# Right projections of a two-layer graph attention: scattered by last edge and spread by a 0/1 matmul

**Profiler page.** The page is one execution under the profiler, slowest core; times in us unless marked ns, Lnnn a source line. Parts: engine busy times, 40 slices in busy tenths (PEclk is TensorE's granted clock), DMA queues, the critical chain, the costliest instruction groups (busy, mean ns, idle before and its releaser), DMA issues. The chain is left out here.

```text
span 7230.6 us, 118610 instructions
## 1 busy us (share of the span) xinstructions
PE 4435.3 (61%) x22840; PEld 3423.4 (47%) x22840; DVE 5044.1 (70%) x20374; ACT 3733.6 (52%) x10127; POOL 4495.0 (62%) x4199
## 2 busy tenths in 40 slices
PE   0455555559999996655556699999974444440000
PEld 0233333349999996111111599999972222220000
DVE  1566666658888887777777699999974444446666
ACT  0222222236666665777777699999972222222222
POOL 0687888844443445777777455555547777757776
PEclk9856666679999998676677799999985555555555
DMA  8544444446665566888888565555545555547777
GB/s 250 116 79 78 79 79 79 79 94 209 205 210 200 201 210 204 281 296 290 291 295 275 180 214 205 200 195 193 190 138 151 162 156 158 162 127 265 260 246 237
DMA packets 616102, 1363.06 MB, mean 189 GB/s; under 512 B 83324, under 2 KB 243085, under 8 KB 614968
## 3 DMA queue, kind: packets, MB, share of 16 engines
q1 hardware_dynamic: 377912, 808.02, 33.2%
q0 software_dynamic: 226672, 500.64, 27.3%
q10 hardware_dynamic: 11248, 51.91, 1.8%
HBM read 861.28 MB, written 622.49 MB: 205 GB/s over the span
## 5 line engine op out<-in xcount | busy, mean ns | idle before, releaser
L1830 PE MATMUL np_op<-np_w_part,np_hTa 128*128 128x258 f32 x6256 | 1045.1, 289 | 1.2 <-DVE np_hTb L1731 1.1
L1253 POOL DMA_INDIRECT ed_gr<-xr,ed_idx x784 | 843.2, 1076 | 239.1 <-issue 210.5
L1126 POOL TENSOR_TENSOR np_g<-np_lr 128x516 f32<-128x516 f32 x391 | 508.4, 1300 | 771.8 <-DVE np_own L1064 643.5
L1249 POOL DMA_INDIRECT ed_gl<-xl,ed_idx x784 | 846.5, 1080 | 226.7 <-issue 185.4
L1409 PE MATMUL ed_acc<-ed_v,ed_same 128*128 128x512 f32 x784 | 638.5, 910 | 444.7 <-ACT ed_out L1289 420.2
L1264 ACT ACTIVATE ed_ab<-ed_g 128x512 f32<-128x512 f32 (+1 forms) x784 | 409.2, 522 | 891.9 <-DVE ed_g L1309 891.7
L1830 PEld LDWEIGHTS np_op<-np_w_part,np_hTa 128*128 128x128 f32 x6256 | 859.4, 190 | 2.4 <-DVE np_hTb L1731 1.5
L1309 DVE TENSOR_TENSOR ed_g<-ed_gl,ed_gr 128x516 f32<-128x516 f32 (+1 forms) x784 | 435.7, 556 | 595.5 <-issue 435.8
L1409 PE MATMUL ed_acc<-ed_gl,ed_same 128*128 128x256 f32 x784 | 459.4, 690 | 538.8 <-ACT ed_out L1289 391.9
L1152 PE MATMUL np_lp<-np_w_part,np_hTa 128*128 128x344 f32 x3128 | 782.5, 333 | 0.2
L896 POOL DMA_INDIRECT x<-l_sums,l_sidx x392 | 627.4, 1601 | 161.3 <-issue 121.8
(11 more groups left out here) (255 smaller groups left out, 13129.5 us busy)
## 6 DMA issues: line engine op xcount, KB each, us to landing
oute<-ed_out SPq DMA_DIRECT2D x49, 2080.0 KB
xl<-np_lr SPq DMA_DIRECT2D x65, 1548.0 KB
xr<-np_lr SPq DMA_DIRECT2D x65, 1548.0 KB
np_l<-xl SPq DMA_DIRECT2D x65, 1536.0 KB
oute<-ed_out SPq DMA_DIRECT2D x49, 1032.0 KB
xl<-np_lr SPq DMA_DIRECT2D x65, 771.0 KB
xr<-np_lr SPq DMA_DIRECT2D x65, 771.0 KB
x<-in_x_dram SPq DMA_DIRECT2D x5, 10000.0 KB, 103.4
```

Of the source, the lines that this page charges most:

```text
L1126: nc.gpsimd.tensor_tensor(g[t.slot % 3][:], lr[S.q][:, j, 0:F + H], lr[S.q][:, j, F + H:2 * (F + H)], ALU.add).then_inc(s["g_ready"], 1)
L1249: pool.indirect_dma_start(gl[t.slot][:], None, xl, bass.IndirectOffsetOnAxis(idx[S.q][:, S.j, 0:1], 0), bounds_check=k["n"] - 1).then_inc( ...
L1253: pool.indirect_dma_start(gr[t.slot % 8][:], None, xr, bass.IndirectOffsetOnAxis(idx[S.q][:, S.j, 1:2], 0), bounds_check=k["n"] - 1).then_ ...
L1830: ins = nc.tensor.matmul(op[q][:, i, 0:G + 2], h[:, c * P:(c + 1) * P], w_parts[part][:, c, i, :], start=(n == 0), stop=(n == 3 * KC - 1))
```

**Timings so far.**

| | us |
|---|---|
| median of three runs | 7248.19 |
| the profiled execution's own time | 7232.3 |
| its span in the profile | 7230.6 |

**Reference program.**

```python
h = relu(layernorm(x))
x = x + segment_sum(edge_weight[:, None] * h[dst], src, N)      # stage l0, the sum is x1
h = relu(layernorm(x))
def gatv2_conv(x, src, dst, Wl, Wr, att, bias, heads, ch):
    xl, xr = x @ Wl, x @ Wr
    g = xl[src] + xr[dst]
    e = einsum('ehc,hc->eh', leaky_relu(g, 0.2), att)
    p = exp(e - segment_max(e, dst)[dst])
    alpha = p / segment_sum(p, dst)[dst]
    return segment_sum(alpha[:, :, None] * xl[src], dst) + bias
h = relu(gatv2_conv(h, src, dst, W1l, W1r, a1, b1, 4, 128))     # 512 wide
x = x + gatv2_conv(h, src, dst, W2l, W2r, a2, b2, 1, 256)       # 256 wide
```

**Patch.** The right projections are no longer stored by node. GpSimd scatters the row of each node, by indirect DMA, to the position of that node's last edge in a table `xe` with one row per edge; nodes without edges are skipped. `xe` is filled with zeros during `weighted_scatter`. A new stage `spread_last` fills the last row of each tile with the right row of the node that this row's edge points to. `edge_softmax` loads `xe` in whole tiles, four at a time, and spreads the rows over the edges by a matmul with a 0/1 matrix (`pick`) into PSUM, where VectorE reads them for the addition.

```diff
 # weighted_scatter
+            for n in range(T // G):
+                sp.wait_ge(s["sums_ready"], 4 * n + 1)
+                sp.dma_start(xe[n * G * P:(n + 1) * G * P, :].rearrange("(p j) w -> p j w", j=G),
+                             zeros[:].unsqueeze(1).to_broadcast([P, G, xe.shape[1]])).then_inc(cleared, 16)
...
+            pool.wait_ge(lastv_out, 16 * NC)
+            for c in range(NC):
+                pool.indirect_dma_start(k["lastpos"][:, c:c + 1], None, lastv.rearrange("(v o) -> v o", o=1),
+                                        bass.IndirectOffsetOnAxis(k["last_dst_i"][:, c:c + 1], 0),
+                                        bounds_check=lastv.shape[0] - 1).then_inc(lastpos_in, 16)
 # node_projections and node_hidden
+def row_scatters(nc, pool, at, scattered, rows, ready, at_ready, s, k, R, xe):
+
+    def stage(t):
+        S, w = Super(t), R.width(t)
+        wait_count(pool, scattered[S.q], 16 * J * S.u)
+        settle(pool, k["passed"]["pool"])
+        nc.gpsimd.tensor_copy(at[S.q][:, 0:w], k["lastidx"][:, bass.ds(S.start, w)]).then_inc(s[at_ready], 1)
+
+    def scatter(t):
+        S, j, p = Super(t), t.slot % J, (R.rest if R.tail(t) else P)
+        if j == 0:
+            pool.wait_ge(s[at_ready], S.n + 1)
+        for name in ready:
+            pool.wait_ge(s[name], t.n + 1)
+        settle(pool, k["passed"]["pool"])
+        pool.indirect_dma_start(xe, bass.IndirectOffsetOnAxis(at[S.q][0:p, j:j + 1], 0), rows(S, j)[0:p],
+                                None, bounds_check=k["t"] * P - 1, oob_is_err=False).then_inc(scattered[S.q], 16)
...
-                for i, table in enumerate((xl, xr)):
-                    ap, p = R.dram(table, t)
-                    settle(sp, k["passed"]["sp"])
-                    sp.dma_start(ap, lr[S.q][0:p, 0:w, i * (F + H):(i + 1) * (F + H)]).then_inc(stored[S.q], 16)
+                sp.dma_start(ap, lr[S.q][0:p, 0:w, 0:F + H]).then_inc(stored[S.q], 16)
...
-            pipeline(pool, R.tiles, UNROLL, [(19, add)], R.tiles - 1)
+            pipeline(pool, R.tiles, UNROLL, [(17, R.first(stage)), (19, scatter), (19, add)], R.tiles - 1)
...
-            pipeline(pool, R.tiles, UNROLL, [(0, R.first(stage)), (0, gather), (17, add)], R.tiles - 1)
+            pipeline(pool, R.tiles, UNROLL, [(0, R.first(stage)), (0, gather), (16, R.first(stage_rows)),
+                                             (17, scatter), (17, add)], R.tiles - 1)
+def spread_last(nc, k, name, xe):
...
+            for c in range(NC):
+                pool.indirect_dma_start(row[:, c, :], None, xe,
+                                        bass.IndirectOffsetOnAxis(k["lastpos"][:, c:c + 1], 0),
+                                        bounds_check=T * P - 1).then_inc(row_in, 16)
...
+                sp.dma_start(tiles[c * P:c * P + n, P - 1, :], row[0:n, c, :]).then_inc(stored, 16)
 # edge_softmax
+                sp.dma_start(xe_rows[c % 3][:].rearrange("p j b w -> p j (b w)"),
+                             xe[bass.ds(t.n * P, 4 * P), :].rearrange("(j p) w -> p j w", p=P)
+                             ).then_inc(xe_in[c % 3], 16)
...
-                pool.indirect_dma_start(gr[t.slot % 8][:], None, xr,
-                                        bass.IndirectOffsetOnAxis(idx[S.q][:, S.j, 1:2], 0),
-                                        bounds_check=k["n"] - 1).then_inc(gr_in[t.slot % 8], 16)
...
+            def choose(t):
...
+                wait_count(dve, s["spread_ready"], t.n - 2)
+                nc.vector.tensor_scalar(pick[t.slot % 3][:], rows[r][:, S.j * P:(S.j + 1) * P],
+                                        rk[r][:, S.j, 1:2], None, ALU.is_equal).then_inc(s["pick_ready"], 1)
...
-                nc.vector.tensor_tensor(g[t.slot % 3][:], gl[t.slot][:], gr[r][:], ALU.add).then_inc(s["g_ready"], 1)
+                nc.vector.tensor_tensor(g[t.slot % 3][:], gl[t.slot % U][:],
+                                        spread[t.slot % 2][:, :, 0:WB], ALU.add).then_inc(s["g_ready"], 1)
...
+            def expand(t):
...
+                wait_count(pe, s["g_ready"], t.n - 1)
+                for b in range(B):
+                    ins = nc.tensor.matmul(spread[t.slot % 2][:, b, 0:WB], pick[t.slot % 3][:],
+                                           xe_rows[c % 3][:, t.slot % 4, b, :], start=True, stop=True)
+                ins.then_inc(s["spread_ready"], 1)
```

More of the change, by code:

```diff
@@ L22 @@
 G = 8
-GROUP_UNROLL = 3 * G
+GROUP_UNROLL = 6 * G
 NC = 4
@@ L159, in __init__ @@
     def __init__(self, tile):
-        self.q, self.j, self.u = tile.slot // G, tile.slot % G, tile.u
-        self.n = tile.u * (GROUP_UNROLL // G) + self.q
+        r = tile.slot // G
+        self.q, self.j, self.u = r % 3, tile.slot % G, tile.u * 2 + r // 3
+        self.n = tile.u * 6 + r
         self.start = self.n * G
@@ L461, in edge_columns @@
         prv = [ph.sb(f"prv{c}", [P, 1]) for c in range(NC)]
-        begins = [ph.sb(f"begins{c}", [P, P]) for c in range(NC)]
+        begins = [ph.sb(f"begins{c}", [P, P + 1]) for c in range(NC)]
         flags = [ph.sb(f"flags{c}", [P, 3, P]) for c in range(NC)]
@@ L587, in _ @@
                              "hi": [k["li"][:, t0:t0 + rows, 3]],
-                             "rank": [k["rank"][:, t0:t0 + rows]]}[name]
+                             "rank": [k["rank"][:, t0:t0 + rows, 0]],
+                             "rank_last": [k["rank"][:, t0:t0 + rows, 1]]}[name]
                     for w in where:
@@ L677, in _ @@
             sp.wait_ge(lastv_in, 32)
+            sp.wait_ge(cleared, 16 * (T // G))
         @block.scalar
@@ L753, in _ @@
             nc.vector.memset(ones[:], 1.0)
+            nc.vector.memset(zeros[:], 0.0)
             nc.vector.memset(dfirst[:], -5.0)
@@ L935, in split_weights, with tail_count, node_projections @@
     return n + 2
-def node_projections(nc, k, x1, wl, wr, xl, xr):
+def row_scatters(nc, pool, at, scattered, rows, ready, at_ready, s, k, R, xe):
[13 more added lines that the diff above has]
+                                None, bounds_check=k["t"] * P - 1, oob_is_err=False).then_inc(scattered[S.q], 16)
+    return stage, scatter
+def tail_count(R, U, q):
+    full = (R.supers - 1 - q) // U + 1
+    return 16 * (J * full + (1 if R.supers % U == q else 0))
+def node_projections(nc, k, x1, wl, wr, xl, xe):
     R = k["rows"]
@@ L974, in node_projections @@
         rp = [ph.ps(f"rp{q}", [P, 512]) for q in range(2)]
-        loaded, stored = ph.sems("loaded", U), ph.sems("stored", U)
+        at = [ph.sb(f"at{q}", [P, J], I32) for q in range(U)]
+        loaded, stored, scattered = ph.sems("loaded", U), ph.sems("stored", U), ph.sems("scattered", U)
         names = ("weights", "order", "split", "stats", "moments", "root", "inverse", "shift", "normed", "turned",
                  "hT1_ready", "hT2_ready", "lp_ready", "rp_ready", "l_ready", "r_ready", "g_ready", "ab_ready",
-                 "own_ready", "own_kept")
+                 "own_ready", "own_kept", "at_ready")
         s = {n: ph.sem(n) for n in names}
@@ L1127, in add @@
                                         ALU.add).then_inc(s["g_ready"], 1)
-            pipeline(pool, R.tiles, UNROLL, [(19, add)], R.tiles - 1)
+            stage, scatter = row_scatters(nc, pool, at, scattered, lambda S, j: lr[S.q][:, j, F + H:2 * (F + H)],
+                                          ("l_ready", "r_ready"), "at_ready", s, k, R, xe)
+            pipeline(pool, R.tiles, UNROLL, [(17, R.first(stage)), (19, scatter), (19, add)], R.tiles - 1)
+            for q in range(U):
+                pool.wait_ge(scattered[q], tail_count(R, U, q))
         @block.tensor
@@ L1158, in _, with edge_softmax @@
             pipeline(pe, R.tiles, UNROLL, [(17, products), (14, transposes)], R.tiles - 1)
-def edge_softmax(nc, k, name, xl, xr, oute, flags_d, ranks_d, att, H):
-    T, U = k["t"], GROUP_UNROLL
+def spread_last(nc, k, name, xe):
+    T, W = k["t"], xe.shape[1]
+    with ExitStack() as ctx:
+        ph = Phase(nc, ctx, name)
+        row = ph.sb("row", [P, NC, W])
+        row_in, stored = ph.sem("row_in"), ph.sem("stored")
+        block = ctx.enter_context(nc.Block())
+        @block.gpsimd
+        def _(pool):
+            for c in range(NC):
+                pool.indirect_dma_start(row[:, c, :], None, xe,
+                                        bass.IndirectOffsetOnAxis(k["lastpos"][:, c:c + 1], 0),
+                                        bounds_check=T * P - 1).then_inc(row_in, 16)
+        @block.sync
+        def _(sp):
+            sp.wait_ge(row_in, 16 * NC)
+            tiles = xe[0:T * P, :].rearrange("(t p) w -> t p w", p=P)
+            for c in range(NC):
+                n = min(P, T - c * P)
+                sp.dma_start(tiles[c * P:c * P + n, P - 1, :], row[0:n, c, :]).then_inc(stored, 16)
+            sp.wait_ge(stored, 16 * NC)
+def edge_softmax(nc, k, name, xl, xe, oute, flags_d, ranks_d, att, H):
+    T, U, UN = k["t"], 3 * G, GROUP_UNROLL
     W = oute.shape[1]
@@ L1174, in edge_softmax @@
```

(80 more changed lines are left out.)

88 lines of the change are left out of this document (52 added, 36 removed).

**Predicted.** It took GpSimd's issue of indirect DMAs to bound both edge stages. Terms -270 - 80 + 15 + 80 + 100 + 40 = -115 us from 7248 gave 7133, predicted as 7120 us, range 6920 to 7300.

**Effect.** Slower: a run takes 1.6% more time than it did.

The changed kernel takes 7367.68 us (median of four runs, 7364.39 to 7373.79) against 7249.59 us in the same four rounds: a ratio of 1.0165, with a 95% interval from 1.0151 to 1.018. It is slower by 118 us. In the profiled executions the spans are 7230.6 and 7367.4 us.

| stage | before, us | after, us | difference | forecast |
|---|---|---|---|---|
| `weighted_scatter` (l0), with the clears | 1332 | 1603 | +271 | +100 |
| `node_projections` | 1280 | 1328 | +48 | +15 |
| `edge_softmax`, layer 1 | 1161 | 1175 | +14 | -80 |
| `node_hidden` | 1345 | 1488 | +143 | +80 |
| `edge_softmax`, layer 2 | 1084 | 705 | -379 | -270 |

A forecast was written before the change was run, and what follows sets the result against it.

The forecast's parts named there:

- The clears, estimated at 2 us each, 100 us: In l0, 49 clears write 104 MB beside serial scatters: an estimated 2 us each, 100 us added.
- The forecast's own way to a slower kernel: 49 clears hold up l0's scatters 5 us each, layer 1's matmuls take 3.3 us a tile: 7530 us; chance of slower 0.20.
- a low TensorE clock in layer 1: In layer 1's edge stage, TensorE's clock stays low and its two matmuls take 3.3 us a tile: plus 250 us.
- GpSimd in `node_projections`, "has room, 15 us at most": In `node_projections`, GpSimd, busy 432 of 1073 us under TensorE's 1035, takes the added scatters for 15 us at most.
- GpSimd in `node_hidden`, 3.5 us a tile and 80 us more: In `node_hidden`, GpSimd with the scatter needs some 3.5 us a tile, more than TensorE's time: plus 80 us.
- Layer 1, 80 us saved: In layer 1's edge stage, one gather less takes a tile from 2.86 to 2.65 us, DMA floor 2.5: 80 us saved.
- TensorE's clock, which the prediction feared: In layer 1's edge stage, TensorE's 1.7 us a tile about doubles, which needs a higher clock than 0.69.
- Layer 2, 270 us saved: In layer 2's edge stage, one of two gathers goes; a tile falls from 2.70 to 2.0 us: 270 us saved.
- The spreading stages and the gathers of positions, 40 us: The two `spread_last` stages and the gathers of positions together cost 40 us.

**Why the prediction was wrong: the clears cost nearly three times their estimate.**

The forecast was 7120 us (its terms add up to 7133); the kernel took 7368, slower by 118 us and not faster. The main cause is the zeroing of the edge table during the first stage, `weighted_scatter`, which adds sums into the node table in pairs of tiles, each pair after the one before has landed: the 49 clears lengthened that stage from 1332 to 1603 us. With the same clears moved into a stage of their own ahead of it, the stage took 1340 us. With the same 104 MB cut into 196 pieces, each sent when a pair's additions have landed, it took 1345 us and the kernel 7102.87 us, faster than the one before by 1.8%. The edge stages gave 365 us, more than all the other losses; that layer 2 alone gave 109 us more than forecast was luck, and hid a part of the errors below.

- **The clears, estimated at 2 us each, 100 us: wrong size, 5.5 us each (271/49).** The prediction had the mechanism, serial additions that must land, but beside its 2 us stands only that GpSimd was 80% busy and the DMA engines 0.49; how long an addition is held up was not worked out. A clear started as soon as a pair's sums were ready, which in the trace is while GpSimd issues the second addition of the pair before. That addition's data then ended 8.3 us after the start of its issue instead of 3.5, and the next pair waited 5.8 us. What GpSimd issues in between, two gathers of about 1.4 us with their gaps, could hide no more. In runs that left this stage alone it took 1582 to 1603 us, so a clear cost 5.1 to 5.5 us. The forecast's own way to a slower kernel named 5 us a clear; that half of it came, the other half (a low TensorE clock in layer 1) did not.
- **GpSimd in `node_projections`, "has room, 15 us at most": wrong, 48 us.** The room was there, but the scatter delayed GpSimd's addition until it ran at the same time as VectorE's reductions, whose two inputs both lie in SBUF, the on-chip memory. With the addition put ahead of the scatter, and the same number of scatters, the stage took 1223 us instead of 1328. GpSimd's free share could not show this; VectorE's busy share went from 84% to 99% because its instructions lasted longer. On such pairs the Trainium skill says in "SBUF — State Buffer", section "Who interferes with whom", that a VectorE instruction with two SBUF inputs contends with a GpSimd instruction that reads SBUF, not with one that only writes it. The trace agrees: reductions that began during an addition took 1318 ns on average, those that met none 350.
- **GpSimd in `node_hidden`, 3.5 us a tile and 80 us more: right in kind, wrong in size, 3.70 us and 143 us.** GpSimd's own work does need 3.45 us: with its addition replaced by memsets of about the same length, which read nothing, the stage took 1382 us. The 105 us between the two are the same mutual blocking, the step that the sum did not have: GpSimd's addition lasted 870 ns instead of 663 and VectorE's reduction 655 instead of 471; a part of it was in the kernel before, whose mixing took 411 ns on average against 345 without blocking.
- **Layer 1, 80 us saved: wrong, 14 us lost.** The gathers were taken for the limit, with the DMA engines next at 2.5 us a tile. With one gather gone, VectorE and TensorE's order came first: VectorE's work rose from 2.13 to 2.33 us a tile with the second 0/1 matrix, and once in eight tiles it waited 4.5 us for transposes that stood behind two matmuls in TensorE's queue. With the transposes put first the stage took 1077 us instead of 1175, at a DMA share of 0.89; that is 84 us under the kernel before, about the gain forecast, but whether the same order would have helped that kernel too was not tried. TensorE's clock, which the prediction feared, rose to 0.93 with its load.
- **Layer 2, 270 us saved: right mechanism, 379 us.** The estimate of 2.0 us a tile became 1.80. The granted clock rose here too, from about 0.5 to 0.89, and the old matmul's records shrank from 697 ns to 421, where the sum went by the low clock; what share of the gain this has was not tried.
- **The spreading stages and the gathers of positions, 40 us:** about right, 31 us for the two stages with their barriers, and at most 8 in the first stage.

In sum, +271 for the first stage, +48 and +143 for the node stages, +14 and -379 for the edge stages and +31 for the spreading are +128 of the 137 us between the two profiled executions; the rest lies in small differences ahead of the first stage and behind the last.

**What to carry to other kernels.**

Here a bulk transfer beside a serial chain of small ones was priced by where it lay, not by its bytes: start it on the event that ends a link of the chain, and in pieces that fit the gap to the next, as the run that cost 13 us instead of 271 did. Adding an instruction to an engine with idle time still moves the instructions behind it; look up which operations of VectorE with two SBUF inputs they will now fall on. When the bounding engine of a stage is relieved, account for the next engine as busy plus waits per tile, and look in what order its supplier works.

**What the runs showed of the hardware that was not expected.**

In a stage of their own the 104 MB of zeros took 284 us, 365 GB/s, yet within the first stage the same bytes cost 271 us or 13, according to the moment and the size of the pieces. The addition issued just before a clear moved its data as usual; the one issued with it had to wait, and its first packet came 5.6 us after the start of its issue instead of 2.1. The addition on GpSimd and the reduction on VectorE in `node_hidden` lengthened each other: 663 to 870 ns on one side, 471 to 655 on the other. And TensorE's extra matmuls in the edge stages were partly paid by the clock: in layer 1 the granted clock rose from 0.69 to 0.93 with TensorE busy for 601 instead of 480 of 800 us, and the old matmul's records went from 921 ns to 639.
